# Output projection moved to the end of TensorE's tile, four x slots, a centred and pre-routed Wv, 32x32 scores, and a division seeded by exp

### What is the reference?

```python
x = x + tanh(g_xattn) * wkv(time_decay, time_first, layernorm(x), ctx)   # y_t = num_t / den_t
# then, with z = layernorm(x), L = the 8 batches:
h = silu(z_prev * conv_w[:, 0] + z * conv_w[:, 1])
q, k, v, g = silu(h @ Wq), h @ Wk, h @ Wv, h @ Wg          # 512, 512, 1024, 1024 columns, 16 heads
q, k = rotary(q), rotary(k)
logits = einsum('bhld,hdr->bhlr', v, router_w)             # 2 routes
onehot = one_hot(argmax(logits));  scores = softmax(logits) * onehot
norm = 1 / cumsum(onehot)
o = (causal, same-route q k^T * scores * norm) @ v         # per head of 64 channels
o = (o - mean(o)) / sqrt(var(o) + eps)                     # per head
x = x + tanh(g_ffn) * (silu(g) * o) @ Wout
```

### What does the change do?

- TensorE's order becomes: routing logits, q, the turn of the gate's maximum, k, the sign sums, v0, turn of q, v1, turn of k, the same-route product, g0, turn of the gated output of tile p, g1, scores, o0 of tile p, turn of the normed tile n, values 0, o1 of tile p, values 1.
- x has four slots; the second half of an output tile is added in the step after (prev2).
- Once, at the start, each head's mean is taken out of Wv's columns (so o needs no centring) and Wv is multiplied with the router and summed per head (w_route); the logits are then 8 f32 matmuls of 16 columns from the silu output, on TensorE.
- Scores are 64 products of 32x32 by 32x32 from q and k as they are; the masked copies of q on ScalarE (q_block) go, and masking is 4 operations in place of 2.
- The gate is multiplied with the heads' factor on GpSimd and VectorE multiplies that with o straight from PSUM, by halves.
- The reciprocal goes: ScalarE makes a seed from the denominator's bits with Exp, VectorE does two products and a correction, ScalarE two squares, VectorE one more multiplication.

```diff
 # TensorE, step (cut)
-                    project(ps_g[1], h_hi, h_lo, UV + 1, s_vp, 0)
+                    project(ps_g[1], h_hi, h_lo, UV + 1, s_vp)
+                    after(pe, s_sgn, i + 1)
+                    after(pe, s_th, 2 * i + 1)
                     after(pe, s_rk, i + 1)
                     transposes(ps_t[1], rot_k, s_ktp, as_is)
+                    same_route(i)
+                    unit_ready(i, UG)
+                    after(pe, s_vc, 2 * i + 1)
+                    project(ps_g[0], h_hi, h_lo, UG, s_gp)
                 if prev:
                     for g in range(2):
-                        after(pe, s_gt, p + 1)
+                        after(pe, s_gt, 2 * p + g + 1)
                         transposes(ps_o[g], o_sb[:, g * HALF:(g + 1) * HALF], s_gtp, by_time)
...
+                if main:
+                    unit_ready(i, UG + 1)
+                    after(pe, s_vc, 2 * i + 2)
+                    project(ps_g[1], h_hi, h_lo, UG + 1, s_gp, None, lambda: scores_ready(i))
+                    scores(i)
...
                 if prev:
                     for g in range(2):
                         if main:
-                            after(pe, s_vc, 2 * i + g + 1)
+                            after(pe, s_sg, 2 * i + g + 1)
...
                         for part in range(2):
                             if g == 0:
                                 after(pe, s_gtlo, 2 * p + part + 1)
-                            project(ps_g[g], gt_hi, gt_lo, UO + g, s_up, part)
+                            project(ps_g[g], gt_hi, gt_lo, UO + g, s_up, part,
+                                    (lambda: values_ready(i, g)) if main and part else None)
+                        if g == 0 and nxt:
+                            xn_transposes(n, main)
+                        if main:
+                            values(i, g)
+            def route_logits(i):
+                after(pe, s_h, i + 1)
+                for kc in range(KC):
+                    last = nc.tensor.matmul(ps_t[1][:, 0:H], fa[:, kc * P:(kc + 1) * P], w_route[:, kc * H:(kc + 1) * H],
+                                            start=(kc == 0), stop=(kc == KC - 1))
+                last.then_inc(s_dl, 1)
+            def scores(i):
+                for g in range(NG):
+                    for n in range(NBLK):
+                        for h in range(HG):
+                            dims = slice(h * DK, (h + 1) * DK)
+                            tokens = slice(g * P + n * BLK, g * P + (n + 1) * BLK)
+                            last = nc.tensor.matmul(ps_sc[h][n * BLK:(n + 1) * BLK, g * BLK:(g + 1) * BLK],
+                                                    k_sb[dims, tokens], q_sb[dims, tokens], start=True, stop=True)
+                last.then_inc(s_sp, 1)
 # ScalarE
+            def seed(n):
+                ...
+                A(ek[:, :], fa[:, :].bitcast(I32), ACT.Exp, scale=SEED_SLOPE, bias=seed_b).then_inc(s_seed, 1)
+            def polynomial(n):
+                ...
+                A(ek[:, :], fa[:, :], ACT.Square, bias=minus_one).then_inc(s_poly, 1)
+                act.wait_ge(s_poly, 2 * n + 1)
+                A(ek[:, :], ek[:, :], ACT.Square, bias=half_c).then_inc(s_poly, 1)
-            def q_block(i, g):
-                ...
-                for h in range(HG):
-                    last = A(q_blk[g % 2][:, h * P:(h + 1) * P], q_sb[:, g * P:(g + 1) * P], ACT.Copy,
-                             scale=head_m[:, h:h + 1])
 # VectorE
+            def recurrence_ratio(n):
+                dve.wait_ge(s_seed, n + 1)
+                dve.wait_ge(s_num, n + 1)
+                V.tensor_tensor(fa[:, :], fa[:, :], ek[:, :], ALU.mult).then_inc(s_near, 1)
+                V.tensor_tensor(fb[:, :], fb[:, :], ek[:, :], ALU.mult).then_inc(s_nr, 1)
+                dve.wait_ge(s_near, n + 1)
+                dve.wait_ge(s_nr, n + 1)
+                V.scalar_tensor_tensor(fb[:, :], fa[:, :], 2.0, fb[:, :], ALU.subtract, ALU.mult).then_inc(s_cor, 1)
+            def recurrence_output(n):
+                dve.wait_ge(s_cor, n + 1)
+                dve.wait_ge(s_poly, 2 * (n + 1))
+                V.scalar_tensor_tensor(fb[:, :], ek[:, :], 0.75, fb[:, :], ALU.add, ALU.mult).then_inc(s_y, 1)
+            def step(i, slot, main, nxt, nxt2, prev, prev2):   # VectorE's new order, cut
+                final(i - 2, 1, ...); V.tensor_reduce(ossq, ...); denominator_terms(n); signs(i)
+                denominator_scan(n); out_scale(p); rotate(...); numerator(n); route_coefficients(i)
+                V.tensor_tensor(o_sb[:, part], ps_o[g][:, :], sg[:, part], ALU.mult)   # two halves
+                recurrence_ratio(n); same(i); recurrence_output(n); output_transpose(n); residual(n, ...)
+                V.tensor_tensor(gt_lo[:, part], ps_o[g][:, :], gt_hi[:, part], ALU.subtract)   # two halves
+                mask(i, 0..3); first_norm(i + 2, ...); gate_scale(i); conv_products(n, 0); conv_products(n, 1)
+                conv_sum(n); final(p, 0, ...); h_low(n)
 # GpSimd
+            def router_products(u):      # once: 4 products of 128x1024 per unit of Wv
+                ...
+                    G.tensor_tensor(by_head(sg, DV), by_head(sg, DV), per_head(fac, 0, H, DV), ALU.mult)\
+                     .then_inc(s_sgf, 1)
-                    G.tensor_tensor(o_sb, o_sb, sg, ALU.mult).then_inc(s_og, 1)
-                        G.tensor_tensor(tmp[:, part], v[:, part], router_d[:, part], ALU.mult).then_inc(s_vr, 1)
```

More of the change, by code:

```diff
@@ L34 @@
 F32 = mybir.dt.float32
+I32 = mybir.dt.int32
 F16 = mybir.dt.float16
@@ L123, in flamingo_layer @@
         to_batch = turn[:, 0:P]
+        w_route = turn[:, P:2 * P]
         q_sb = work[:, 4 * C:4 * C + HALF]
@@ L283, in pipeline @@
         def pipeline(eng, step):
[L286 to L294, removed]
+            step(0, 0, True, True, True, False, False)
+            step(1, 1, True, True, True, True, False)
+            with eng.Fori(2, LOOPED - 1, 4) as i:
+                for r in range(4):
+                    step(i + r, (2 + r) % 4, True, True, True, True, True)
+            for i in range(LOOPED + 2, N - 2):
+                step(i, i % 4, True, True, True, True, True)
+            step(N - 2, (N - 2) % 4, True, True, False, True, True)
+            step(N - 1, (N - 1) % 4, True, False, False, True, True)
+            step(N, N % 4, False, False, False, True, True)
+            step(N + 1, (N + 1) % 4, False, False, False, False, True)
         def rotate(eng, E, i, half_of_tmp, src, dst, parts, done):
@@ L334, in _ @@
             load_x(1, 1)
-            for u in range(2, 6):
-                load_unit(u)
[L337 to L343, removed]
+            for dst, src in ((causal_m[:, :], causal), (cos2[:, :], cos_rows), (sin2[:, :], sin_rows),
+                             (cnt_c[:, :], count_rows),
+                             (x_ring[:, 2, :], router[0:1, :].to_broadcast([P, C])),
+                             (x_ring[:, 3, :], router[1:2, :].to_broadcast([P, C]))):
+                sp.dma_start(dst, src).then_inc(s_router, 16)
+            for u in range(2, 8):
+                load_unit(u)
             sp.wait_ge(s_xnp, 2)
             load_v(1)
[L346 to L352, removed]
+            sp.wait_ge(s_wprod, 8)
+            sp.wait_ge(s_wroute, 8)
+            def step(i, slot, main, nxt, nxt2, prev, prev2):
+                if prev2:
+                    after(sp, s_fin, 2 * (i - 1))
+                    sp.dma_start(out[:, bass.ds((i - 2) * TT, TT), :], x_ring[:, (slot + 2) % 4, :])\
                       .then_inc(s_store, 16)
                 if nxt2:
-                    after(sp, s_store, 16 * i)
-                    load_x(i + 2, (slot + 2) % 3)
+                    after(sp, s_store, 16 * (i - 1))
+                    sp.wait_ge(s_x, 16 * (i + 2))
+                    load_x(i + 2, (slot + 2) % 4)
                     after(sp, s_xnp, 2 * (i + 2))
@@ L389, in unit_ready, with step @@
                     wait_lo(pe, u)
-            def step(i, slot, main, nxt, nxt2, prev):
+            def step(i, slot, main, nxt, nxt2, prev, prev2):
                 n, p = i + 1, i - 1
                 if main:
+                    if not opening(i):
+                        route_logits(i)
                     unit_ready(i, UQ)
+                    bank_free(i, 0, prev2)
                     after(pe, s_hlo, 2 * i + 1)
-                    after(pe, s_sg, 2 * i - 1)
                     project(ps_g[0], h_hi, h_lo, UQ, s_qp, 0)
-                if main:
                     after(pe, s_hlo, 2 * (i + 1))
                     project(ps_g[0], h_hi, h_lo, UQ, s_qp, 1)
+                if prev:
+                    gate_max_turn(p)
+                if main:
                     unit_ready(i, UK)
[L402 to L405, removed]
+                    bank_free(i, 1, prev2)
+                    project(ps_g[1], h_hi, h_lo, UK, s_kp)
                     if opening(i):
-                        bound_row(7)
```

(202 more changed lines are left out.)

316 lines of the change are left out of this document (111 added, 205 removed).

### Where does the old version spend its time?

One profiled execution on the slowest core, in us unless ns is written; L12 is line 12 of the kernel. 1 busy time (PEld: TensorE's weight loads), 2 busy tenths in 40 slices (PEclk: granted clock), 3 DMA queues, 4 the chain that ended last, 5 costly groups with the idle time before them and its releaser, 6 DMA issues.

```text
span 2133.4 us, 32296 instructions
## 1 busy us (share of the span) xinstructions
PE 1692.9 (79%) x12215; PEld 820.3 (38%) x12215; DVE 1699.4 (80%) x2115; ACT 717.8 (34%) x1252; POOL 764.8 (36%) x772
## 2 busy tenths in 40 slices
PE   0157888888888888888888888888888888888896
PEld 0023443344434443443433444443444444434443
DVE  3887878898788889788878988878898887888852
ACT  4543332333333232333323333332333333323331
POOL 0114323444433344443234444323444432344431
PEclk9988999999999999999999999999999999999998
DMA  9200011001100100110110011011000110100100
GB/s 286 92 10 11 30 31 31 12 20 30 31 30 30 31 12 19 30 31 30 30 31 10 21 30 31 30 30 31 12 19 30 31 30 30 30 16 15 31 11 21
DMA packets 23518, 70.32 MB, mean 33 GB/s; under 512 B 2400, under 2 KB 2656, under 8 KB 23392
## 3 DMA queue, kind: packets, MB, share of 16 engines
q1 hardware_dynamic: 23392, 68.37, 10.7%
HBM read 51.59 MB, written 16.78 MB: 32 GB/s over the span
## 4 chain that ended last, share of the span: by engine, by line
PE 27%; DVE 23%; POOL 21%; issue 20%; ACT 5%; SPq 2%; DMA 1%; POOLq 1%; DVEq 0%; ACTq 0%
PE ps_g L377 7%; PE ps_g L378 7%; PE ps_g L381 7%; DVE fa L922 5%; POOL small L1119 4%; DVE seg L768 3%; POOL small L1111 3%; POOL big L1131 3%; PE ps_s L498 2%; DVE fb L761 2%; PE ps_o L514 2%; POOL big L1148 2%; POOL small L1115 2%; POOL vx L1105 1%; POOL big L1142 1%
## 5 line engine op out<-in xcount | busy, mean ns | idle before, releaser
L377 PE MATMUL ps_g<-big,h_hi 128*128 128x512 f16 x1536 | 616.2, 401 | 59.3 <-issue 36.1
L378 PE MATMUL ps_g<-big,h_hi 128*128 128x512 f16 x1536 | 611.6, 398 | 0.0
L381 PE MATMUL ps_g<-big,h_lo 128*128 128x512 f16 x1536 | 606.9, 395 | 0.0
L1086 POOL TENSOR_TENSOR small<-small 128x1 f32<-128x1 f32 x64 | 14.1, 221 | 921.3 <-DVE small L753 912.5
L377 PEld LDWEIGHTS ps_g<-big,h_hi 128*128 128x128 f16 x1536 | 160.6, 105 | 259.0 <-issue 85.7
L381 PEld LDWEIGHTS ps_g<-big,h_lo 128*128 128x128 f16 x1536 | 157.1, 102 | 202.7 <-issue 37.5
L377 PE MATMUL ps_g<-big 128*128 128x512 f16 x512 | 199.7, 390 | 33.0 <-DVE big L825 33.0
L378 PEld LDWEIGHTS ps_g<-big,h_hi 128*128 128x128 f16 x1536 | 155.9, 102 | 170.5 <-issue 26.8
L922 DVE RECIPROCAL fa<-fa 128x512 f32<-128x512 f32 x64 | 214.1, 3345 | 0.0
L378 PE MATMUL ps_g<-big 128*128 128x512 f16 x512 | 199.7, 390 | 0.0
L381 PE MATMUL ps_g<-big 128*128 128x512 f16 x512 | 198.2, 387 | 0.0
(11 more groups left out here) (143 smaller groups left out, 2849.1 us busy)
## 6 DMA issues: line engine op xcount, KB each, us to landing
x_ring<-in_x SPq DMA_DIRECT2D x32, 512.0 KB
vx<-in_ctx SPq DMA_DIRECT2D x32, 512.0 KB
out<-x_ring SPq DMA_DIRECT2D x32, 512.0 KB
big<-in_wv SPq DMA_DIRECT2D x2, 2048.0 KB, 22.7
big<-in_wg SPq DMA_DIRECT2D x2, 2048.0 KB, 21.9
big<-in_wout SPq DMA_DIRECT2D x2, 2048.0 KB, 16.0
big<-in_wq SPq DMA_DIRECT2D x1, 2048.0 KB, 14.1
big<-in_wk SPq DMA_DIRECT2D x1, 2048.0 KB, 19.5
```

What stands on the lines that cost most here:

```text
L377: nc.tensor.matmul(dst[:, :], hi, hi_of(u)[:, kc * HALF:(kc + 1) * HALF], start=(kc == 0), stop=False)
L378: nc.tensor.matmul(dst[:, :], hi, lo_of(u)[:, kc * HALF:(kc + 1) * HALF], start=False, stop=False)
L381: last = nc.tensor.matmul(dst[:, :], lo, hi_of(u)[:, kc * HALF:(kc + 1) * HALF], start=False, stop=(kc == KC - 1))
```

### What were the times without the change?

| | before |
|---|---|
| time, median of 3 runs | 2133.79 us |
| the profiled execution: its time, its span | 2135.26 us, 2133.4 us |
| TensorE busy (matmuls), weight loads | 1692.9 us (79%), 820.3 us |
| VectorE busy | 1699.4 us (80%) |
| ScalarE busy | 717.8 us (34%) |
| GpSimd busy | 764.8 us (36%) |
| granted TensorE clock, mean | 0.931 |
| chain that ended last, by engine | PE 27%, DVE 23%, POOL 21%, issue 20%, ACT 5% |

### What was expected?

TensorE was to become the bound, at 54.5 us a step against 62.4: 2134 - 237 (30 x 7.9 saved) + 20 (start) = 1917, forecast as 1920 us, between 1855 and 1995.

### Did it help?

The kernel now needs 15.6% less time.

The changed kernel takes 1802.05 us (median of 4 runs, 1798.36 to 1802.49) against 2133.49 us beside it: a ratio of 0.8442, 95% interval 0.8428 to 0.8457, 331 us less. The forecast was 1920 us, its range ended at 1855. The profiled execution took 1798.36 us over a span of 1796.4 us.

A forecast was written before the change was run, and what follows sets the result against it.

The forecast's parts named there:

- TensorE becomes the bound.: In the steady steps, TensorE at a full clock limits the time, at about 52 us of its own work a step.
- TensorE's content is about 52 us a step, plus 2.5 us for waits, 54.5 us.: Steady step: 52 us of TensorE work plus 2.5 us of waits gives 54.5 us, saving 237 us over thirty steps.
- The logits: Routing logits newly on TensorE: sixteen records with f32 loads of 0.19 us each, about 3 us a step.
- The waits feared behind the turn of the next tile: Only o1 and values, some 7 us, cover a conv, silu and split chain of 6 to 8; 2.5 us including other waits.
- the way to 2200 us: Late conv products on VectorE bare the chain behind tile n's turn, halved clock: 64 us a step, 2200 us; slower 0.04.
- The start pays back some 20 us.: Before the first projections, centring and routing Wv on VectorE and GpSimd add some 20 us to the time.
- VectorE falls to about 46 us: VectorE's busy time in a steady step falls from 51.7 us to about 46 us with the work removed.
- The routing no longer waits for v, so the stand of 3.5 us per step should go.: TensorE's stand for the route signs, 10.5 us in three steps, should go because routing no longer needs v.

### Why was the prediction wrong in size and right in direction?

**The main cause.** The gain of 331 us is above all the output projection's new place at the end of TensorE's list, with the lists of the other engines that go with it: with that order put back alone, the kernel took 2028.4 us in place of 1802.1, 226 us more. The reason is in the trace of that run: TensorE reached the turn (the transposition) of the gated output up to 4.7 us before VectorE had the product (3.9 us in the mean), and stood again for its low part (the second of its two f16 parts), together 91 us in 1000. In the changed kernel g0 and g1 run first, the product is 3.7 us early, and a plain step has TensorE busy 49.88 of 49.93 us at a granted clock of 1.00. The seeded division is worth 69 us more: with the reciprocal put back alone the kernel took 1871.2 us. All the rest (routing from h, 32x32 scores, centring, the slots as far as the order doesn't need them) is worth some 33 us as far as it was measured, which is beside the old order and the reciprocal: with both put back the kernel took 2097.1 us against 2129.7 of the kernel before.

**"TensorE becomes the bound."** Right in what came: its share of the chain went from 27% to 87%, and its waits for other engines in the steady steps are gone. The reasons given were not enough: the forecast takes work off VectorE and frees the routing from v, and counts the new order only as a risk. With both of these kept and the old order put back, TensorE had 40% of the chain and a step took 59.05 us. That TensorE became the bound hangs on a step that the forecast did not count as a gain.

**"TensorE's content is about 52 us a step, plus 2.5 us for waits, 54.5 us."** This is the step that failed. The content measured 49.9 us in a plain step: 192 projection matmuls at 0.22 us (three in a row start at 1139.08, 1139.29 and 1139.51 us) are 42 us, and the turns, scores, values and logits together under 8. The logits cost 1.9 us, not 3: the forecast added up sixteen loads that overlap (48 loads of 0.196 us each fill 5.8 us). For the other 1 us too much it gives no terms. The waits feared behind the turn of the next tile don't exist: o1 and the values cover the chain of conv, silu and split, so the way to 2200 us wasn't taken either. What remains above 49.93 us is 1.8 us a step in the mean, which the forecast didn't price: some 7 us at each of six turns of the loop, 9.4 us in the last step, where TensorE stands 9.1 us for the last gated output, and 2.5 us in the first. So 51.72 us a step, not 54.5; the 31 steps gave back 324 us, not 237, and these 87 us are most of the 118 by which the forecast missed.

**"The start pays back some 20 us."** Wrong in sign. Step 0 did grow by 35 us (77.2 to 112.3) with centring and routing Wv in it, but the first projection starts at 61.1 us instead of 108.4, so that step 1 begins 12 us earlier. That is the other 32 us of the miss. The division isn't the cause: with the reciprocal put back alone the projections start at 64.1 us, and in the kernel before without its reciprocals at 101.1. By the chains of the two starts, VectorE of the kernel before waited for the router's vectors, a transfer from 47.6 us to 56.1 us, ahead of the first division, which began at 62.5 us; after the change the division's last pass starts at 33.7 us, ahead of that load's use. That this wait is the cause was read from the traces and not tried by itself.

**"VectorE falls to about 46 us", with TensorE as the bound.** It fell to 43.3 us, and the difference matters. With the reciprocal VectorE was busy 46.4 us of each step and the step took 53.98 us, almost the 54.5 forecast. Its busy share of 82% says nothing of slack: the low part of the gated output is ready 0.3 us before the matmul that waits for it, so VectorE's list up to that point is within 0.3 us as long as TensorE's.

**"The routing no longer waits for v, so the stand of 3.5 us per step should go."** It went, but little hung on it: in the run with the old order and the reciprocal it was gone too, and a step took 61.1 us against 62.2. Another stand, for the gated output, took its place. What the routing is worth in the new order wasn't tried. Likewise the reciprocals left out of the kernel before gave 2.0 us of 6.7 a step.

**What stays open.** The run with the old order also moved the output additions and the gate's maximum on VectorE's list and two groups of ScalarE's copies; the named waits cover 5.4 us of its 7.3 us a step, the rest (slow matmuls behind the stands, ScalarE's table loads) was not taken apart. The order was not tried with three x slots, and routing, scores and centring were not undone one by one; in the new order, where TensorE has no other wait left, each may be worth more than its part of the 33 us. With the fourth slot the loop's body also went from three steps to four, so that its stand, which the kernel before had too (27.2 us in 6 times from 500 to 1500 us), comes less often; that is part of the 33 us.

### What carries over to other kernels?

Where every engine runs its list in order, a wait is removed by putting work that is ready in front of the work that waits: here the two halves of the gate's projection moved ahead of the output projection, with the other engines' lists in step, gave three times what a cheaper division gave. Look for the distance between an input's end and its reader in the timeline, not for busy shares; an engine with 18% idle time had 0.3 us to spare at the one point that counted. Once one engine is the bound, its idle time in the mean step may nearly all sit in the loop's turn, so a longer loop body is worth a try: here it gave 27 us.

### What did the runs show of the hardware that was not expected?

A turn of the loop costs TensorE a stand of about 3.4 us in a 4-step body, and with the slow matmuls behind it (1.00 to 0.50) some 7 us: 57.39 us against 49.93. With eight steps a turn the time fell from 1802.1 to 1774.6 us. All that the DMA queues moved in the stand from 1045.3 to 1048.6 us were instructions (queue, kind: packets, MB, share):

```profile
q8 instruction: 1, 0.02, 1.9%
q14 instruction: 1, 0.01, 0.6%
```

In the plain step from 1102.7 to 1151.6 us four packets of the first of these queues pass without a stand:

```profile
q8 instruction: 4, 0.07, 0.6%
```

The Trainium skill, "Runtime: NRT & Kernel Launch", section "Instruction fetch mechanics", says that a taken branch whose target isn't in the window held forces a fetch before execution goes on. The return of the stand with the loop's turn and the instructions moved in it agree; that TensorE waited for just this transfer is not shown, since the profile calls the stand only "issue".

VectorE's product of q with the cosines (128x512, f32) takes longer beside GpSimd's new product of gate and factors. The timeline of before, then of after in a plain step, then of after in a long step, where GpSimd rests:

```profile
1008.94 2.92 POOL L1119 TENSOR_TENSOR small<-small 128x16 f32<-128x16 f32 x1
1010.12 0.69 DVE L302 TENSOR_TENSOR big<-big,cos 128x512 f32<-128x512 f32 x1
```

```profile
1111.94 2.76 POOL L1210 TENSOR_TENSOR big<-big,small 128x1024 f32<-128x1024 f32 x1
1112.93 2.32 DVE L313 TENSOR_TENSOR big<-big,cos 128x512 f32<-128x512 f32 x1
```

```profile
1060.91 0.68 DVE L313 TENSOR_TENSOR big<-big,cos 128x512 f32<-128x512 f32 x1
```

0.68 us became 2.32 us while the two ran side by side. Beside GpSimd's small operation of 128x16 in the kernel before it stays at 0.69 us. "GPSIMD Engine Reference" of the Trainium skill, section "1. Specifications", names the SBUF interface as shared with VectorE and contended when VectorE has two SBUF inputs; this case agrees, with more than three times the duration. It cost TensorE nothing here, since VectorE still met every wait, but it lies on VectorE's list ahead of the low part, which has 0.3 us to spare.
